# Layer 3's end as one pipeline, seven tile slots in the node network, and a new split of work in layer 2's attention

## The diff under test

In layer 2's two attention passes ScalarE scales the states, head by head, with one buffer for each of the two units, and VectorE only adds; SyncE's order is own rows, one-hots, then the edge rows one group later, and the state's store nine steps later (eight before). The node network has 7 slots, so its double buffers go by the tile's number instead of the slot's. The three passes and the copy at the end become one pipeline over 13 bunches of up to 4 node tiles: it multiplies the two weight matrices `e_w2` and the lower half of `n_w1` once, transposes sums and nodes together, and writes the output straight from the last add. Before, a node pass added its bias with a matmul; the new pipeline adds it on VectorE.

```diff
@@ attend_pass
-        scaled = ph.sb("scaled", [P, W])
+        scaled = [ph.sb(f"scaled{k}", [P, W]) for k in range(SPAN)]
...
-                in_step(GROUPS, *hots, (t, scale_state(0)), (s, sum_z), (t, add_state(0)), (lag_weigh, subtract), (s, leak), (t, scale_state(1)),
+                in_step(GROUPS, *hots, (s, sum_z), (t, add_state(0)), (lag_weigh, subtract), (s, leak),
...
+            def scale_state(k):                                   # on ScalarE
+                def take(g):
+                    n = SPAN * g + k
+                    act.wait_ge(kept, n + 1)
+                    act.wait_ge(ready, 5)
+                    after(act, stated, n)
+                    for h in range(H):
+                        last = nc.scalar.activation(scaled[k][:, h * X:(h + 1) * X], before(g, k)[:, h * X:(h + 1) * X], ACT.Copy,
+                                                    scale=keep[g % 4][:, k, h:h + 1])
+                    last.then_inc(rescaled, 1)
+                return take
...
+            elif hot_rows is None:
+                in_step(GROUPS, (t, scale_state(0)), (0, make_mask), (t, scale_state(1)), (lag_weigh, raise_), copies[0], (0, take_turned), *copies[1:],
+                        (lag_max, keep_of))
             else:
-                in_step(GROUPS, *firsts, copies[0], (lag_weigh, raise_), *copies[1:], (lag_max, widen), (lag_max, keep_of))
+                in_step(GROUPS, (t, scale_state(0)), copies[0], (t, scale_state(1)), (lag_weigh, raise_), *copies[1:], (lag_max, widen),
+                        (lag_max, keep_of))
...
-                in_step(GROUPS, (0, load_rows), *((lag + 1, f) for lag, f in loads), (1, load_own), (8, store_state))
+                in_step(GROUPS, (0, load_own), *loads, (1, load_rows), (9, store_state))
@@ layer_2_mlp
-    S = 6
+    S = 7
...
-            st = stats[k][g.u % 2]
+            st = stats[k][g.index % 2]
@@ layer_3
-    node_pass(kit, "l3_agg_", {}, ["sums"], ...)
-    node_pass(kit, "l3_inner", {"h": h3, "agg": agg}, ["h", "agg"], ...)
-    node_pass(kit, "l3_out", {"u": u, "x": x3}, ["u"], ...)
+    finish_layer_3(kit, ins, x3, h3, out)
+
+def finish_layer_3(kit, ins, x3, h3, out):
...
+            def load(g):
+                t, m = BUNCH[g]
+                if g >= 4:
+                    sp.wait_ge(copied, 2 * (g - 3))
+                sp.dma_start(h[g % 4][:, 0:m, :], tiles_of_rows(h3, t, m)).then_inc(h_in[g % 4], 16)
+                if g >= 4:
+                    sp.wait_ge(gone[g % 4], 16 * (g // 4))
+                sp.dma_start(x[g % 4][:, 0:m, :], tiles_of_rows(x3, t, m)).then_inc(x_in[g % 4], 16)
+            def store(g):
...
+                sp.wait_ge(added, 2 * (g + 1))
...
+            for g in range(3):
+                load(g)
...
+            in_step(N, (1, store), (0, load_ahead))               # load_ahead(g) loads bunch g + 3
...
+            in_step(N, (0, turn), (1, multiply), (2, turn_inner), (3, multiply_inner))      # TensorE
...
+            in_step(N, (0, copy), (2, relu))                                                 # ScalarE
...
+            in_step(N, (1, add_degree), (3, add_x))                                          # VectorE
@@ build_program
-            layer_3(kit, ins, x[3], h3, x[4], own)
-        with Phase(kit, "out") as ph:
...
-                sp.dma_start(outs["out"], x[4][0:NODES, :]).then_inc(done, 16)
+            layer_3(kit, ins, x[3], h3, outs["out"], own)
```

More of the change, by code:

```diff
@@ L760, in __init__, with index @@
         self.u = offset % slots
+    @property
+    def index(self):
+        return self.it * self.slots + self.offset
     def value(self, mult, add):
@@ L1156, in attend_pass @@
         spread, less, raised, weighed, summed, stated = (ph.sem(n) for n in ("spread", "less", "raised", "weighed", "summed", "stated"))
+        rescaled = ph.sem("rescaled")
         own_in = [ph.sem(f"own_in{u}") for u in range(OWN)]
@@ L1174, in after, with before @@
                 eng.wait_ge(sem, count)
+        def before(g, k):
+            return state[g % STATE][:, k - 1, :] if k else state[(g - 1) % STATE][:, SPAN - 1, :]
         @block.vector
@@ L1287, in take @@
                 def take(g):
-                    n, u = SPAN * g + k, g % STATE
-                    before = state[u][:, k - 1, :] if k else state[(u - 1) % STATE][:, SPAN - 1, :]
+                    n = SPAN * g + k
                     dve.wait_ge(kept, n + 1)
-                    after(dve, stated, 2 * n)
-                    v.tensor_tensor(scaled[:, :].rearrange("p (h x) -> p h x", h=H), before.rearrange("p (h x) -> p h x", h=H),
-                                    keep[g % 4][:, k, :].unsqueeze(2).broadcast_to([P, H, X]), ALU.mult).then_inc(stated, 1)
+                    after(dve, stated, n)
+                    v.tensor_tensor(scaled[k][:, :].rearrange("p (h x) -> p h x", h=H), before(g, k).rearrange("p (h x) -> p h x", h=H),
+                                    keep[g % 4][:, k, :].unsqueeze(2).broadcast_to([P, H, X]), ALU.mult).then_inc(rescaled, 1)
                 return take
@@ L1299, in take @@
                     dve.wait_ge(summed, g + 1)
-                    dve.wait_ge(stated, 2 * n + 1)
+                    dve.wait_ge(rescaled, n + 1)
                     if k == 0 and g >= STATE:
                         dve.wait_ge(state_out[u], 16 * (g // STATE))
-                    v.tensor_tensor(state[u][:, k, :], scaled[:, :], SUMS[:, k * W:(k + 1) * W], ALU.add).then_inc(stated, 1)
+                    v.tensor_tensor(state[u][:, k, :], scaled[k][:, :], SUMS[:, k * W:(k + 1) * W], ALU.add).then_inc(stated, 1)
                 return take
@@ L1379, in sums @@
                 pe.wait_ge(weighed, g + 1)
-                after(pe, stated, 2 * SPAN * g)
+                after(pe, stated, SPAN * g)
                 for c in range(G):
@@ L1429, in keep_of @@
                 act.wait_ge(fallen, g + 1)
-                after(act, stated, 2 * SPAN * (g - 3))
+                after(act, rescaled, SPAN * (g - 3))
                 for k in range(SPAN):
@@ L1433, in keep_of @@
                     nc.scalar.activation(keep[g % 4][:, k, :], fall[g % 2][:, k, :], ACT.Exp, bias=gate[:, n:n + 1]).then_inc(kept, 1)
-            copies = [(lag_line, copy_lines(q)) for q in range(CHUNKS)]
-            firsts = [] if layer == 2 else [(0, extend)]
-            if hot_rows is None:
-                in_step(GROUPS, (0, make_mask), *firsts, (lag_weigh, raise_), copies[0], (0, take_turned), *copies[1:], (lag_max, keep_of))
-            else:
-                in_step(GROUPS, *firsts, copies[0], (lag_weigh, raise_), *copies[1:], (lag_max, widen), (lag_max, keep_of))
+            def scale_state(k):
+                def take(g):
+                    n = SPAN * g + k
+                    act.wait_ge(kept, n + 1)
[6 more added lines that the diff above has]
+                return take
+            copies = [(lag_line, copy_lines(q)) for q in range(CHUNKS)]
+            t = lag_state
+            if layer == 1:
+                in_step(GROUPS, (0, extend), copies[0], (lag_weigh, raise_), *copies[1:], (lag_max, widen), (lag_max, keep_of))
+            elif hot_rows is None:
+                in_step(GROUPS, (t, scale_state(0)), (0, make_mask), (t, scale_state(1)), (lag_weigh, raise_), copies[0], (0, take_turned), *copies[1:],
+                        (lag_max, keep_of))
+            else:
+                in_step(GROUPS, (t, scale_state(0)), copies[0], (t, scale_state(1)), (lag_weigh, raise_), *copies[1:], (lag_max, widen),
+                        (lag_max, keep_of))
         @block.sync
@@ L1471, in store_state @@
             def store_state(g):
-                sp.wait_ge(stated, 2 * SPAN * (g + 1))
+                sp.wait_ge(stated, SPAN * (g + 1))
                 sp.dma_start(states[SPAN * g:SPAN * (g + 1), :, 0:W].rearrange("n p w -> p n w"), state[g % STATE][:, :, :]).then_inc(state_out[g % STATE], 16)
@@ L2551, in out_bank @@
         def out_bank(g, k):
-            return kit.bank[2 + k + 4 * (g.u % 2)]
+            return kit.bank[2 + k + 4 * (g.index % 2)]
         def first_stats(dve, g, k, x, width):
-            st = stats[k][g.u % 2]
+            st = stats[k][g.index % 2]
             g.back(2).past(scaled[k])
@@ L2640, in members @@
             def members(g):
-                numbers = node_no[g.u % 2]
+                numbers = node_no[g.index % 2]
                 g.back(2).past(made[0])
@@ L2646, in members @@
                 for k in range(CH):
-                    v.tensor_scalar(ge[g.u % 2][0:GP, k, :], numbers[0:GP, :], first[0:GP, k:k + 1], None, ALU.is_ge).then_inc(begun, 1)
+                    v.tensor_scalar(ge[g.index % 2][0:GP, k, :], numbers[0:GP, :], first[0:GP, k:k + 1], None, ALU.is_ge).then_inc(begun, 1)
                 g.past(begun, CH)
                 for k in range(CH):
-                    v.scalar_tensor_tensor(out=member[g.u % 2][0:GP, k, :], in0=numbers[0:GP, :], scalar=behind[0:GP, k:k + 1],
```

(159 more changed lines are left out.)

## The program it belongs to

```python
def _node_attn(q, k, ea, index, n_nodes, w1, b1, w2, w3, b3):      # layer 2, called twice
    h = leaky_relu(concatenate([q, k, ea], axis=-1) @ w1 + b1, 0.2).reshape(-1, N_HEADS, HEAD_DIM)
    logits = einsum('ehd,hd->eh', h, w2)
    m = segment_max(logits, index, num_segments=n_nodes)
    e = exp(logits - m[index])
    z = segment_sum(e, index, num_segments=n_nodes)
    alpha = e / (z[index] + 1e-16)
    v = (concatenate([k, ea], axis=-1) @ w3 + b3).reshape(-1, N_HEADS, HEAD_DIM)
    return segment_sum(alpha[..., None] * v, index, num_segments=n_nodes).reshape(n_nodes, LATENT)
...
x = concatenate([node_feat, sent, recv, glob], axis=1)             # layer 2's node network
h = relu(_layer_norm(x @ mw0 + mb0, ls0, lb0))
h = relu(_layer_norm(h @ mw1 + mb1, ls1, lb1))
return h @ mw2 + mb2
...
diff = h[row] - h[col]                                             # layer 3
e = relu(diff @ e_w1 + e_b1) @ e_w2 + e_b2
agg = segment_sum(e, row, num_segments=h.shape[0])
z = concatenate([h, agg], axis=1)
out = relu(z @ n_w1 + n_b1) @ n_w2 + n_b2
```

## The kernel as it stood

| what | value |
|---|---|
| time, median of 3 runs | 12619.32 us |
| time of the profiled execution | 12607.39 us |
| its span | 12605.4 us |
| granted TensorE clock, mean of the span | 0.823 of full speed |
| PE busy | 7955.9 us, 63% |
| DVE busy | 8117.0 us, 64% |
| ACT busy | 4645.9 us, 37% |
| POOL busy | 7740.6 us, 61% |

### One profiled run, no edit

One profiled execution on the slowest core, in us unless ns is written; L12 is line 12 of the kernel. 1 busy time (PEld: TensorE's weight loads), 2 busy tenths in 40 slices (PEclk: granted clock), 3 DMA queues, 4 the chain that ended last, 5 costly groups with the idle time before them and its releaser, 6 DMA issues. The chain is left out here.

```text
span 12605.4 us, 197256 instructions
## 1 busy us (share of the span) xinstructions
PE 7955.9 (63%) x55829; PEld 5863.7 (47%) x55829; DVE 8117.0 (64%) x24665; ACT 4645.9 (37%) x11986; POOL 7740.6 (61%) x7609
## 2 busy tenths in 40 slices
PE   2666564444677734777622666646666589777777
PEld 1444454443455522555412555534454444455555
DVE  9720452222899966999864999969999857522220
ACT  1343112221466631766501333424444323233320
POOL 5777677776777757777575666646666400077750
PEclk7788785555899977999966888879999889789885
DMA  5999993336877767777768888877666611122232
GB/s 167 302 309 309 292 282 101 105 104 127 246 212 212 211 154 223 214 213 213 169 223 157 255 256 255 255 167 200 199 201 199 158 48 29 41 52 52 52 47 86
DMA packets 1997775, 2236.94 MB, mean 177 GB/s; under 512 B 331915, under 2 KB 1627296, under 8 KB 1996635
## 3 DMA queue, kind: packets, MB, share of 16 engines
q1 hardware_dynamic: 1631195, 1189.67, 32.4%
q0 software_dynamic: 365504, 1034.65, 30.6%
HBM read 1529.77 MB, written 696.92 MB: 177 GB/s over the span
## 5 line engine op out<-in xcount | busy, mean ns | idle before, releaser
L1502 POOL DMA_INDIRECT l_attend_rows<-pair_table,idx_d x1856 | 1943.6, 1047 | 630.4 <-issue 560.0
L746 POOL DMA_INDIRECT l_sum_gat<-l_hw,idx_s x928 | 908.4, 979 | 1298.2 <-DVEq L929 1012.6
L878 DVE TENSOR_TENSOR acc<-acc,bank 128x129 f32 x1392 | 404.0, 290 | 2005.2 <-PE bank L865 1800.8
L1502 POOL DMA_INDIRECT l_attend_sent_gat<-latent_table,idx_s x928 | 981.4, 1057 | 733.7 <-DVE l_attend_sent_prod L1210 390.6
L1502 POOL DMA_INDIRECT l_attend_recv_gat<-latent_table,idx_d x928 | 991.3, 1068 | 605.7 <-DVE l_attend_recv_prod L1210 355.2
L1417 ACT CAST l_attend_lines<-bank 128x512 bf16<-128x512 f32 x1856 | 1030.5, 580 | 167.6 <-PE bank L1364 93.6
L746 POOL DMA_INDIRECT l_neigh_x<-y,idx_d x928 | 885.3, 954 | 303.0 <-issue 281.6
L639 POOL DMA_INDIRECT rows_by_dst<-edges_row,edges_pos_d x830 | 827.4, 997 | 266.8 <-issue 245.0
L1361 PE MATMUL bank<-ident_bf,l_attend_hot 128*128 128x512 bf16 x1856 | 719.3, 388 | 380.3 <-ACT l_attend_lines L1417 379.5
L865 PE MATMUL bank<-l_neigh_x,l_neigh_oh 128*128 128x129 f32 x1856 | 477.8, 438 | 619.3 <-issue 606.3
L865 PEld LDWEIGHTS bank<-l_neigh_x,l_neigh_oh 128*128 128x128 f32 x1856 | 415.6, 329 | 674.2 <-issue 674.2
(11 more groups left out here) (496 smaller groups left out, 23636.4 us busy)
## 6 DMA issues: line engine op xcount, KB each, us to landing
l_attend_hot<-one_hots_by_dst SPq DMA_DIRECT2D x464, 256.0 KB
l_attend_recv_rows<-rows_by_dst SPq DMA_DIRECT2D x232, 512.0 KB
l_attend_sent_rows<-rows_by_src SPq DMA_DIRECT2D x232, 512.0 KB
rows_by_edge<-edges_row SPq DMA_DIRECT2D x166, 650.0 KB
l_attend_own<-own_pair SPq DMA_DIRECT2D x928, 99.0 KB
states<-l_attend_state SPq DMA_DIRECT2D x464, 136.0 KB
l_edges_x<-rows_by_dst SPq DMA_DIRECT2D x232, 264.0 KB
one_hots_by_dst<-l_neigh_hot SPq DMA_DIRECT2D x232, 256.0 KB, 2.4
```

What stands on the lines that cost most here:

```text
L746: pool.indirect_dma_start(out=self.gat[u][:, c, 0:self.width], out_offset=None, in_=self.table, in_offset=bass.IndirectOffsetOnAxis(ap=sel ...
L878: kit.nc.vector.tensor_tensor(into, into, kit.bank[g.u][:, k * width:(k + 1) * width], ALU.add).then_inc(added[g.u], 1)
L1502: pool.indirect_dma_start(out=into[g % n][:, c, :], out_offset=None, in_=table, in_offset=bass.IndirectOffsetOnAxis(ap=index[:, g * G + c: ...
```

## A guess before measuring

VectorE was taken to set the step in layer 2's attention, TensorE to be busy nearly throughout the node network; gains of 230 (attention), 68 (node network) and 200 us (end) add to 498 us, so 12120 us, range 12040 to 12270 us.

## On the chip

The edit saved 2.6% of the run time.

The changed kernel takes 12298.8 us (median of 4 runs, 12281.78 to 12301.54) against 12619.2 us before: a ratio of 0.9743 with a 95% interval of 0.9726 to 0.976. That is 320 us less where 498 us were forecast, and above the range of 12040 to 12270 us.

A forecast was written before the change was run, and what follows sets the result against it.

The forecast's parts named there:

- The scaling's size: Layer 2's attention: moving state scaling off VectorE frees 2 x 0.295 us in each of 232 groups and two passes, 274 us.
- ScalarE has room: Layer 2's attention: ScalarE, busy 120 (recv) and 138 (sent) of 300 us, can take over the state scaling.
- the wrong pass: Sent pass of layer 2: ScalarE's new work lies ahead of the one-hots that TensorE waits for; no separate size.
- the DMA engines would take gain back: Recv pass of layer 2: DMA share rises from 0.87 to about 0.95; with some gain lost to waits, attention counts 230 us.
- the new order of loads costs nothing: SyncE's loads in layer 2's attention: no cost, as each load still has about two steps before its use.
- The node network: Member products, TensorE busy 294 of 300 us: five tiles fewer at 13.6 us each give 68 us.
- The end: From last edge sum to span's end: 362 us become 160 us, thirteen bunches at about 11 us plus 20; gain 200 us.
- The strongest way to the other side: Layer 2's attention: ScalarE's round trip or late edge rows cost VectorE 1.3 us in 464 groups, about 12680 us; slower 0.04.

## Looking back

### Why the prediction was wrong

The time fell by 320 us to 12298.8 us where 498 us were forecast. All of the miss is in layer 2's attention, which gained 30 us instead of 230. The main cause is one place in the order of ScalarE's work in the recv pass: the scaling of the state stood behind two decays of another group that wait for VectorE's last operation of the step. VectorE, the engine that sets the pace, then waited at its add in nearly every group (86.5 us in 228 waits), and recv went from 1520 to 1552 us. With the scaling alone put ahead of those decays, recv took 1453 us and the whole 12200 us, about 100 us less than the changed kernel. With the second scaling moved as well recv took 1443 us, so the order cost up to 109 of the missing 200 us. The other 91 us are the freed time, which was counted too large, and waits.

- **The scaling's size was wrong.** The prediction took 2 x 0.295 us a group, 274 us in all, for what VectorE is freed of. That is the recorded duration of the operation, but the next one starts 0.20 us behind it. With each state scaled twice on VectorE, the kernel grew by 170 us for 928 operations, 0.183 us each. So 170 to 190 us were there to win and not 274. The Trainium skill, "Perfetto Trace Analysis", section "Optimizing Scalar/DVE Operations", says of an operation's data-access overhead that the "profiled instruction latency is about twice this, since the write-acknowledgement half overlaps with the next instruction". The trace agrees in kind: 0.29 us recorded, 0.20 us from start to start. By the figures of the Trainium skill's "Vector Engine (DVE) Microarchitecture Reference", section 5.2 (1.0417 ns a column and about 75 ns an instruction), an estimate for 130 columns is 0.21 us.
- **"ScalarE has room" was the step that failed.** The prediction let ScalarE take over the scaling at almost no wait. It was argued from ScalarE's busy share (120 of 300 us in recv), with 44 us of all attention's gain set aside for waits. The share says nothing of when a result is there. In recv the decays need `fall`, VectorE's last operation of a step. From there through two decays and two scalings to VectorE's add it takes about 1.1 us, and VectorE has one product of 0.60 us to cover it. That costs 0.51 us in a step, more than the 0.41 us that the two scalings had held it for. The median step went from 6.35 to 6.49 us, and with the scaling ahead of the decays to 5.97 us: 0.52 us less, as the chain says.
- **The prediction worried about the wrong pass.** It looked at sent, where ScalarE also makes the one-hots. There VectorE makes a one-hot (0.68 us) between `fall` and the product, which covers the decays and the scaling: it waited for ScalarE in 6 steps only, 3.6 us. The median step fell by 0.41 us, from 6.92 to 6.51 us, the whole of two scalings. Sent gained 61.5 us of the 85 to 95 us that its share of the freed time is. No run tried the remainder; the trace shows 23.4 us of waits for sums that TensorE finished late in 53 times, before 11.2 us in 15, and three steps of 12 to 20 us near the end of the pass.
- **That the DMA engines would take gain back didn't hold for most of the pass.** A DMA share of 0.95 was expected in recv; it was 0.85, and with the wait for ScalarE gone it was 0.91 at 271 GB/s and a step of 6.09 us. Only over 100 us near the end of recv was it 0.94, and 1.00 with the wait gone; there TensorE waited 47.4 us in 7 times, and 55.1 us in 12 times, for edge rows. The kernel before has such steps too, at a share of 0.96.
- **That the new order of loads costs nothing held.** With the old order put back the kernel took 12308.4 us, a ratio of 0.9741 to the kernel before against 0.9743. It brings nothing either that the runs show.
- **The node network held.** Five tiles fewer at 13.6 us were forecast as 68 us; the member products span 655.7 us against 723.7 us, 68.0 us less.
- **The end held, but two errors offset each other.** 200 us were forecast and 220.7 us came: 140.5 us instead of 160 us. The bare wait of a bunch for its load was estimated at 3 to 4 us and was mostly about 5.5 us, and a bunch with it took 11.9 us, against about 11 us forecast. But only nine of the thirteen have that wait, as the first four are loaded ahead. The prediction had charged it to all.
- **The strongest way to the other side was the right mechanism with too large a size.** It named ScalarE's round trip or late edge rows, at 1.3 us in each of 464 groups. It came as about half a microsecond or a little more in the 232 groups of recv and made that pass slower, but not the kernel.

The sum as it came: 29.8 us for attention (-31.7 and 61.5), 68.0 us and 220.7 us make 318.5 us. The other stages took 12.9 us more together, so the spans of the two profiled executions differ by 305.6 us. The medians differ by 320.4 us, as the profiled execution of the kernel before was 12 us faster than its median and that of the changed kernel 3 us slower; that 318.5 and 320.4 us lie so close is chance.

Moving the scaling ahead gave 100 to 109 us in recv, more than the 86.5 us of recorded waits for ScalarE. An idle stretch in the record is shorter than the delay (0.42 us recorded, 0.51 us lost); with 0.09 us more for each of 228 waits, an estimate from these rows, it is 107 us. The fall of the median step, 0.52 us over 231 steps, makes 120 us; part of it went in the longer steps at the end of the pass. VectorE's waits for late sums of TensorE fell as well, from 39.7 to 29.0 us. What stays open is how much of the 91 us outside the order each of these waits cost.

### What to carry to other kernels

When work is moved off the engine that sets the pace, its gain is the time from start to start, not the recorded duration, and it has to come back in time: follow the result through the other engine's list, whose order makes it wait for whatever stands ahead of it, also for work of another group. Ask what the receiving engine does between the last thing that this chain waits for and the first use of the result; if that is shorter than the chain, the work isn't off the path. The cure can be one place in a list: here the scaling ahead of the decays gave back some 100 us.

### What the runs showed of the hardware

- Small VectorE operations of 128 x 130 f32 are recorded with 0.28 to 0.295 us and follow each other at 0.20 us. After a wait this overlap is lost, so a recorded idle time of 0.42 us delayed the step by 0.51 us.
- On ScalarE a scaling of 128 x 65 with a scale for each partition took 0.336 us, and two together 0.57 us. The Trainium skill, "ScalarE: Activation LUTs", section "What ACT_TABLE_LOAD costs", has 280 ns and 0.833 ns an element for an activation with one such operand, and 93 ns of overlap between two: an estimate of 334 ns, with which the trace agrees. So one VectorE operation that held its engine for 0.20 us became two ScalarE operations of 0.57 us together.
- TensorE's sums for one group (8 instructions) took 1.13 us in most steps of recv and up to 2.07 us in some. What differs is the granted clock, which is 0.50 over the long sums at 7110.95 us of the changed kernel and 1.00 over the short ones at 7117.89 us, the levels of 1.2 and 2.4 GHz. The mean of 0.88 in this part of the pass hides it. Of some 228 sums 64 took 1.9 us or more, before 46, and 34 with both scalings moved ahead. These are the late sums: up to 8230 us of the changed kernel VectorE waited at its add behind all 56 that took 1.9 us or more, and behind 2 of the other 153. The wait for TensorE there was 39.7 us in the whole pass, before 24.8 us. Ahead of the long sums TensorE was mostly idle for 2.7 to 2.8 us:

```profile
7110.95 2.07 PE L1390 MATMUL bank<-l_attend_recv_w,l_attend_recv_oh 128*128 128x130 f32 x8 [2.78 <-DVE l_attend_recv_w L1291]
7117.89 1.13 PE L1390 MATMUL bank<-l_attend_recv_w,l_attend_recv_oh 128*128 128x130 f32 x8 [1.68 <-issue]
...
7110.90:7113.10 2.20, 2.15 (x13) 2.09 (x14) 1.46 (x7) 0.96 (x4) 1.00 (x2) 0.50 0.52 147
7117.80:7119.10 1.30, 1.21 (x14) 1.22 (x15) 1.13 (x6) 0.29 (x2) 0.80 (x1) 1.00 1.11 373
```

But a wait as long stood ahead of 52 of the sums of 1.13 us too, so the idle time alone doesn't decide it.
